# Twenty further bfloat16 identity matmuls between a decoder's attention and its experts

### What does this kernel compute?

```python
h = x1 + attended @ W_out                 # output projection of the sparse cross attention
x2 = layernorm(h)                         # over the 256 features
# experts' attention: 8 experts, gated by cosine similarity
hs = layernorm(x2, ln1_w, ln1_b)
share = softmax(masked(normalize(hs) @ normalize(smha_sim, 0) - sigmoid(gates)))
q, k, v = (sum_e share[e] * (hs @ proj[e]) for proj in (q_proj, k_proj, v_proj))
# causal attention, o_proj weighted by expert, a second norm, and 8 experts of two matrices each
```

### What does the change do?

It adds 15 matmuls behind the output projection, at the end of the front half, into the bank of the last transposed chunk, which has been read by then, and 5 at the start of the experts' block, into the bank of the first transposes, which overwrite them. Each multiplies the 128x128 bfloat16 identity by itself, repeated four times: 128x512 results. No semaphore is signalled or awaited for them.

```diff
                     rest(turn(b, "aT", attended, range(1, DC)))
                     for i in range(NT):
                         project_attended(b, i, (1,))
+                    for _ in range(15):
+                        pe.matmul(plan[("aT", 1)].ap[:, :], ident_bf[:, :],
+                                  ident_bf[:, :].unsqueeze(1).broadcast_to([P, NT, P]), start=True, stop=True)
...
+                first = opened(("nT", 0, 0))
+                for _ in range(5):
+                    pe.matmul(first.ap[:, :], keep["ident_bf"][:, :],
+                              keep["ident_bf"][:, :].unsqueeze(1).broadcast_to([P, NT, P]), start=True, stop=True)
                 turn(0, 0)
                 turn(0, 1)
                 pe.wait_ge(consts, 2)
```

### What did one profiled run look like?

The page is one execution under the profiler, slowest core; times in us unless marked ns, Lnnn a source line. Parts: engine busy times, 40 slices in busy tenths (PEclk is TensorE's granted clock), DMA queues, the critical chain, the costliest instruction groups (busy, mean ns, idle before and its releaser), DMA issues. The chain is left out here.

```text
span 386.3 us, 5095 instructions; the slowest of 8 cores (374.8 to 386.3 us)
## 1 busy us (share of the span) xinstructions
PE 314.3 (81%) x1646; PEld 228.3 (59%) x1646; DVE 285.5 (74%) x861; ACT 157.7 (41%) x310; POOL 86.9 (23%) x101
## 2 busy tenths in 40 slices
PE   0488298879998989649999999999984959778982
PEld 0246268435554534339999755999973749344631
DVE  5599970878999965965775588979988767783472
ACT  0303127825555768132224224768561312564300
POOL 8316305540000000031365525300001001420020
PEclk9959665557999999965799999999997596995798
DMA  6707529400040300015055750200000000000000
GB/s 124 232 1 98 67 41 124 111 2 0 3 110 22 90 3 0 2 31 188 2 150 147 133 140 14 96 3 1 2 2 0 0 1 2 0 0 2 0 1 27
DMA packets 24914, 18.99 MB, mean 49 GB/s; under 512 B 6616, under 2 KB 22552, under 8 KB 24888
## 3 DMA queue, kind: packets, MB, share of 16 engines
q1 hardware_dynamic: 23336, 18.25, 21.1%
q10 hardware_dynamic: 1552, 0.42, 0.8%
HBM read 15.13 MB, written 0.26 MB: 40 GB/s over the span
## 5 line engine op out<-in xcount | busy, mean ns | idle before, releaser
L932 DVE CUSTOM_DVE_ANT_0 bank<-bank,mask 128x512 f32<-128x512 f32 x64 | 43.0, 706 | 3.9 <-PE bank L1180 3.7
L1180 PE MATMUL bank<-k_stack,q_stack 128*128 128x512 f32 x64 | 31.9, 542 | 2.7 <-DVE mx L932 2.7
L955 DVE SCALAR_TENSOR_TENSOR probs<-e,cntT 128x512 f32<-128x512 f32 x40 | 27.0, 684 | 8.0 <-ACT e L735 7.9
L1199 PE MATMUL bank<-q_stack,k_stack 128*128 128x512 f32 x64 | 27.4, 446 | 4.7 <-ACT e L735 2.9
L735 ACT ACTIVATE e<-bank 128x512 f32<-128x512 f32 x40 | 23.0, 597 | 13.2 <-PE bank L1199 13.1
L2379 POOL TENSOR_TENSOR m_rstd<-m_ve,m_neg_half 128x2 f32<-128x2 f32 (+1 forms) x9 | 7.6, 841 | 78.5 <-DVE m_ve L2525 48.5
L1199 PEld LDWEIGHTS bank<-q_stack,k_stack 128*128 128x128 f32 x64 | 12.5, 196 | 19.9 <-issue 9.2
L1971 PE MATMUL bank<-wqkv_high,e_nT_high 128*128 128x384 f32 x64 | 23.9, 374 | 0.0
L1512 POOL TENSOR_TENSOR e_w_low<-room,e_w_high 128x1024 fp32r<-128x1024 f32 x8 | 19.1, 2397 | 19.1 <-ACT e_w_high L1596 18.9
L1971 PE MATMUL bank<-wqkv_low,e_nT_high 128*128 128x384 f32 x64 | 23.4, 365 | 0.0
L1971 PE MATMUL bank<-wqkv_high,e_nT_low 128*128 128x384 f32 x64 | 23.3, 363 | 0.0
(11 more groups left out here) (394 smaller groups left out, 858.1 us busy)
## 6 DMA issues: line engine op xcount, KB each, us to landing
room<-in_L_ffn_w_dram SPq DMA_DIRECT2D x8, 512.0 KB, 3.9
q_stack<-wqkv_high SPq DMA_DIRECT2D x12, 128.0 KB, 5.5
k_stack<-wqkv_high SPq DMA_DIRECT2D x8, 128.0 KB, 5.7
room<-in_L_ffn_k_proj_dram SPq DMA_DIRECT2D x2, 512.0 KB, 5.1
m_fw_raw<-in_L_ffn_o_proj_dram SPq DMA_DIRECT2D x1, 1024.0 KB, 7.4
m_fw_raw<-in_L_attn_w2T_dram SPq DMA_DIRECT2D x1, 1024.0 KB, 6.1
ft<-in_xT_dram SPq DMA_DIRECT2D x1, 512.0 KB, 9.1
x<-in_x_dram SPq DMA_DIRECT2D x1, 512.0 KB, 11.8
```

Of the source, the lines that this page charges most:

```text
L932: dve.tensor_tensor_reduce(f.ap[:, :], f.ap[:, :], mask[:, i, :], 1.0, TINY, ALU.add, ALU.max, mx[:, i, hd:hd + 1]).then_inc(f.read, 1)
L955: dve.scalar_tensor_tensor(out=probs[:, k % (2 * HG), :], in0=e[:, weighed_before(k) % AHEAD, :], scalar=1.0, in1=cntT[:, t, :], op0=ALU.m ...
L1180: pe.matmul(f.ap[:, :], q_stacks[g][:, hd % HG, i * P:(i + 1) * P], k_stacks[g // 2][:, hd % HG, :], start=True, stop=True).then_inc(f.ful ...
L1199: pe.matmul(f.ap[:, :], k_stacks[g // 2][:, n, t * P:(t + 1) * P], q_stacks[g][:, n, :], start=not logged, stop=True).then_inc(f.full, 1)
```

### How fast was the old version?

| | before |
|---|---|
| median of 3 runs (lowest, highest) | 387.74 us (385.98, 390.47) |
| profiled execution: its own time | 388.09 us |
| its span, slowest core (core 4) | 386.3 us |
| spans of cores 0 to 7 | 384.2, 383.4, 374.8, 378.0, 386.3, 375.1, 377.8, 381.4 us |
| mean granted TensorE clock, cores 0 to 7 | 0.853, 0.866, 0.879, 0.894, 0.850, 0.879, 0.865, 0.886 |
| TensorE busy (core 4) | 314.3 us, 81% of the span |
| VectorE busy | 285.5 us, 74% |
| ScalarE busy | 157.7 us, 41% |
| GpSimd busy | 86.9 us, 23% |

### What was expected?

TensorE was taken to bound the experts' projections: some 16 us of half-clock work taking about half gains 7 to 8 us, less 1 for the five, so -7 us. Forecast 380.5 us, range 375.0 to 388.5.

### Did it help?

Faster: a run takes 1.2% less time than it did.

| | before | after |
|---|---|---|
| median, the runs timed side by side | 385.98 us (5 runs) | 381.21 us (5 runs) |
| after / before | | 0.988, 95% interval 0.983 to 0.993 |
| profiled execution: its own time | 388.09 us | 380.59 us |
| its slowest core's span | 386.3 us (core 4) | 378.8 us (core 0) |

The kernel is about 4.8 us faster.

The account below looks back on a forecast made before the run.

Parts of the forecast that it names:

- the idle stretch itself costs nothing, and the half clock behind it does: Between output projection and experts: TensorE's 6.57 us idle are not lost themselves; the half clock (1.2 GHz) behind them costs.
- the fifteen cost nothing: Behind the output projection: fifteen matmuls fill at most 5.7 us of idle time and end before VectorE does.
- the five cost about 1 us at full clock and 2 us at half: In front of the experts' transposes: five matmuls are on the path, 1 us at full clock, 2 us at half.
- the clock stays up or returns soon after 170: Start of the experts: clock back then, not at 188, so some 16 us of half-clock work takes about half.
- a shift of the experts' end carries to the end of the kernel: Experts' projections: bound by TensorE, so a shift of their end should carry through; -7 us for a core like core 4.
- The strongest way to the other side: Before the experts: some 3 us idle still lowers one core's clock, returning as late; it ends at 389 us; slower 0.07.

Follow-up runs that it names:

- the second session: The changed kernel with all twenty matmuls, unedited, timed once more against the kernel before: 386.85 us against 388.75 us, ratio 0.993.

### Why the prediction came out right, and which of its steps did not

The forecast was 380.5 us (375.0 to 388.5), faster; measured were 381.21 us against 385.98 us. The main cause of the gain is TensorE's granted clock behind the idle stretch between the output projection and the experts: the added matmuls shorten the time that TensorE works at 1.2 instead of 2.4 GHz, from 10 to 20 us per core to 3 to 10 us (17 us on one core of sixteen). Below, the experts' stretch is the time from the last output projection matmul to the first transpose of the memory half. That the value came so near is in part luck. The forecast took 7.2 us off a kernel of 387.74 us, the median of three runs; the gain was 4.8 us, and the kernel before came out at 385.98 us in five runs. Point by point:

- **That the idle stretch itself costs nothing, and the half clock behind it does: right.** Before the change the clock fell about 5 us behind the last projection. On five cores it stayed at half for 20.5 us, and these took 134.9 to 136.9 us for the experts' stretch; on three it lasted 10.2 us, and these took 130.4 us. With 28 such matmuls that nearly fill the gap, and none in front of the transposes, the half clock lasted 3.4 us and all eight cores took 129.3 to 130.5 us, though the transposes began no earlier (6.9 us behind the start of the last projection matmul, as before). The microseconds do not weigh the same: the first 10.3 us less of half clock gave 4.8 us, the next 6.8 us about 1 us. The Trainium skill, TensorE: Matmul & The Clock Gate, section "What's actually happening", says that the gate passes half of the pulses when the engine has been idle and that its monitor runs free of the kernel's start. The trace agrees with the first (10.3 us more of half clock cost a typical core 135.2 - 130.4 = 4.8 us, nearly half of it); the second would fit that cores with the same program got 20.5 or 10.2 us, but no run here shows it.
- **That the fifteen cost nothing: right.** They take 3.40 us and end 3 us before VectorE does. With them alone the mean core took 131.5 us instead of 133.6 for the stretch, and the kernel's ratio was 0.993 (0.988 to 0.997), as good as with all twenty in the second session (0.993). They carry the gain as far as it can be told.
- **That the five cost about 1 us at full clock and 2 us at half: right.** The transposes start 1.07 us later with all twenty, 2.1 us later with the five alone. What the forecast didn't price is what they bring. With the five alone the clock is back some 19 us behind the projection on six cores, where it took 25 us on most cores before, but the ratio is 0.998 (0.992 to 1.003). The mean core took 134.5 us with the five alone, 131.5 us with the fifteen alone, and 131.8 and 131.65 us with all twenty in two profiles. As two profiles of unchanged code gave 133.6 and 135.1 us, no gain or loss by the five can be told. Nor is it shown that they leave fewer cores with a long half clock: with the fifteen alone it was two in eight, with all twenty one in sixteen.
- **That the clock stays up or returns soon after 170: wrong, and this is the term that was mis-sized.** The sum counted some 16 us of half-clock work as done in half the time, 7 to 8 us, less 1 for the five; that is 6 to 7 us, of which the forecast took the upper end for a core with the long half clock. The clock still fell on every core. In the first profile it fell on six cores 8 us behind the projection instead of 5, inside or just behind the shorter idle stretch, and was back after 10.2 us. The return moved from 25.6 to 18.3 us behind the projection: 7.3 us of half-clock work are done in half the time, worth about 3.7 us, less 1.07 us for the five: 2.6 us; measured are 135.2 - 132.3 = 2.9 us. In the second profile the clock fell 12 us behind the projection on seven cores and was back after 3.4 us; the typical core took 130.2 us, 5.0 us less than a long one before. On the mean of the cores, some of which had the short half clock already, the first profiles give 1.8 us. (The cores whose clock was back early before had it at 175.1 us, by the clock record, and not by 174 as the forecast read.)
- **That a shift of the experts' end carries to the end of the kernel: half right.** From the last projection of the experts' attention to the memory half nothing changed on the slowest cores: 80.5 us before (217.2 to 297.7), 80.4 us after (211.3 to 291.7). But the memory half itself took 84.7 and 84.8 us on the mean core in the two profiles of the changed kernel, against 86.2 us before, with not one instruction changed; with the fifteen alone it was 86.7 us. The forecast named the varying clock of this last stage only as something that holds the gain back, and its sum had no term for it. The time of that half depends on where its start falls against the falls and returns of the clock: three cores before had a half clock of 13.7 us some 51 us into it and took 88.6 us. Delaying its start by 0.95 us with added VectorE work, and nothing else changed, left none of the seven cores with the long experts' stretch at 88.6 us; they took 82.4 to 86.7 us. And in the profiles without that delay exactly the five cores on which the clock fell 3.7 to 3.8 us ahead of this start took 88.6 us. So a part of the 4.8 us comes from the memory half, for a reason that the forecast did not have, and whether it would come again with other runs is open.
- **The strongest way to the other side**, a core on which the clock returns as late as before, came close: one core in sixteen kept a half clock of 17 us, back 25.4 us behind the projection, and took 135.8 us for the stretch. It ended at 378.2 us, not at 389, since its memory half took 82.5 us.

What stays open: how much of the 4.8 us is the experts' and how much the memory half's. For the mean core of the profiled runs it is 1.8 and 1.5 us, but the time is that of the slowest of eight cores, whose two parts are drawn from several lengths each, and with so few profiles of each kernel the split of the maximum can't be told. The kernel's gain was 1.2% in one session and 0.7% in another, on the two sides of the 1% that divides the forecast's two likeliest outcomes.

### What carries over to other kernels?

Look at the granted clock behind every idle stretch of TensorE, on all cores: a stretch that costs nothing by itself can cost several us behind it, by how long the clock stays down. Fill such a stretch with matmuls that end before the engine that everybody waits for; those put on the path behind it must earn their own duration back, and here no gain by them could be told. And where the time is the slowest of eight cores, compare kernels by the stretches of all eight beside the total, and in more than one profile: a stage far behind the change can move by more than the change is worth, and the mean of eight cores moved by 1.5 us without any change.

### What did the runs show of the hardware?

- The clock fell even with the gap filled but for 0.53 us and the transposes at full clock: 11.4 to 12.1 us behind the projection, after a stretch of transposes and of the gate's matmuls of 8 columns and of 1, in which TensorE was busy 2.78 us of 4. Whether the small matmuls or the waits between them bring this fall is not shown.
- Continuous work did not bring the clock back at once: on core 4 before, TensorE was busy for all of the 12 us from 174 to 186 at the half clock.
- Behind the projection, the lengths at the half clock came in few values, 3.4, 6.8, 10.2, 13.7, 17.1 and 20.5 us, and core by core the same program got one or another.
- More work ahead of a block made the block faster: with 0.95 us of added VectorE work ahead of it, the memory half of core 4 took 83.6 instead of 88.6 us.
- A full-clock start-to-start step of the 512-column bfloat16 matmul is 0.216 us (28 of them span 6.21 us, so 27 steps are 6.21 - 0.38), where each one's own duration reads 0.38 us. The Trainium skill, TensorE: Matmul & The Clock Gate, section "Wait — 56ns, not 53.3ns?", has 215.7 ns for it; the trace agrees.
